# Attention output computed transposed, with V as the stationary tile

## The edit

V with its column of ones (128 x 65) becomes the stationary tile and the unit's probabilities, up to 512 columns, stream in float32, so that the output stands as 64 dimensions plus one row of denominators by up to 512 positions, in one PSUM bank. ScalarE copies it to `o_raw` in two halves and the row of denominators to `den_row`, three copies for each half group. The denominators go by DMA onto 64 partitions, VectorE inverts them, and two more DMAs through DRAM spread the inverses over all partitions; VectorE then multiplies the transposed output into `o_tok`. The store and load of `o_scr` and the eight transposes ahead of the projection go. `q_mx` holds one copy of a group's queries instead of two pairs' worth, V of each group is loaded by itself into one buffer, and the ticks are set anew.

```diff
...
-    "trans_o": [9, 10], "proj_o": [10, 11], "trans_h2": [27],
+    "proj_o": [13, 14], "trans_h2": [27], "gate": [28, 29], "up": [28, 32], "trans_hq": [35, 43],
-    "oT": [7, 9], "h2T": [24], "tanh": [26, 31], "hqT": [34, 42], "prepare": [0, 0, 9, 28, 54, 64, 79],
+    "o": [7, 20, 28, 41], "oT": [8, 13], "h2T": [24], "tanh": [27, 29], "hqT": [34, 41],
-    "normalize": [8, 19, 27, 41],
-    "oT": [8, 9], "residual": [11, 13], "norm2": [13], "quant_h2": [13, 16, 19, 19],
+    "max1": [0, 1, 1, 2, 6, 7, 11, 12], "max0": [20, 20, 22, 22, 28, 31, 32, 37], "invert": [20, 42],
+    "normalize": [45, 50], "qk": [1, 8, 12, 19], "h": [38], "stats1": [19], "norm1": [25], "oT": [11, 13],
+    "residual": [14, 15], "norm2": [16], "quant_h2": [16, 18, 19, 20], "h2T": [23],
-    "x": [9], "dup": [17, 20], "v_store": [25, 28], "v_load": [32], "m1": [19], "m0": [34],
-    "o_store": [13, 21, 39, 40], "o_load": [2], "x_again": [9], "y": [47],
+    "x": [9], "dup_q": [21, 41], "dup_k": [19], "v_store": [24, 28], "v_load": [32, 42], "m1": [19],
+    "m0": [29], "den": [8, 20, 29, 42], "r_store": [24, 45], "r_load": [28, 46], "x_again": [9], "y": [47],
...
...
-        v_pos = area[:, SLOTS * 512:SLOTS * 512 + 4 * VC].rearrange(
-            "p (b g t d) -> p b g t d", b=2, g=2, t=NT)
-        o_tok = area[:, SLOTS * 512 + 4 * VC:]
+        v_pos = area[:, SLOTS * 512:SLOTS * 512 + 2 * VC].rearrange("p (g t d) -> p g t d", g=2, t=NT)
+        o_raw = area[:, SLOTS * 512 + 2 * VC:SLOTS * 512 + 2 * VC + HD].rearrange(
+            "p (g j n) -> p g j n", g=2, j=H // 2)
+        o_tok = area[:, SLOTS * 512 + 2 * VC + HD:]
         tok = sb("tok", [P, 512])
-        o_pos = sb("o_pos", [P, 2, 4, D])
+        r_all = sb("r_all", [P, H // 2, HT])
+        den_row = sb("den_row", [1, 512])
+        den = sb("den", [P, 2, TA])
         t_hi = sb("t_hi", [P, 512], F32R)
         t_lo = sb("t_lo", [P, 512], F32R)
...
-        po = ps("po", [P, 4, D + 1])
+        po = ps("po", [P, 512])
...
-            def dup(p, which):
-                sp.wait_ge(qkhi_ok, p.at(2 * QK, QK + QK * which))
-                if which == 0:
-                    sp.dma_start(q_mx[0:D, p.par, :].bitcast(F32), q_st[0:D, p.par, :].bitcast(F32)).then_inc(dup_in, 16)
-                else:
-                    sp.dma_start(k_st[D:P, p.par, :].bitcast(F32), k_st[0:D, p.par, :].bitcast(F32)).then_inc(dup_in, 16)
+            def dup_q(p, g):
+                at0 = in_register(sp, p.at(2 * QK, QK))
+                at1 = in_register(sp, p.at(20, UNITS * (g + 1) - 20))
+                sp.wait_ge(qkhi_ok, at0)
+                if positive(at1):
+                    sp.wait_ge(st_ok, at1)
+                sp.dma_start(q_mx[0:D, g, :].bitcast(F32),
+                             q_st[0:D, p.par, HD * g:HD * g + HD].bitcast(F32)).then_inc(dupq_in[g], 16)
+            def dup_k(p):
+                sp.wait_ge(qkhi_ok, p.at(2 * QK, 2 * QK))
+                sp.dma_start(k_st[D:P, p.par, :].bitcast(F32), k_st[0:D, p.par, :].bitcast(F32)).then_inc(dupk_in, 16)
...
-            def o_store(p, g, ch):
-                sp.wait_ge(o_ok, p.at(4, 2 * g + ch + 1))
-                for t in range(4):
-                    row = D * g + 32 * ch + TA * t
-                    sp.dma_start(o_scr[p.par, row:row + TA, :].rearrange("a (i d) -> i a d", d=D),
-                                 o_pos[:, ch, t, :]).then_inc(o_out[ch], 16)
...
-            def o_load(p):
...
+            def den_load(p, g, ch):
+                sp.wait_ge(oraw_ok, p.at(12, 6 * g + 3 * ch + 3))
+                sp.dma_start(den[HT * ch:HT * ch + HT, g, :],
+                             den_row[:, :].rearrange("o (n a) -> o n a", a=TA)).then_inc(den_in, 16)
+            def r_store(p, g):
+                sp.wait_ge(rden_ok, p.at(2, g + 1))
+                sp.dma_start(r_scr[g].rearrange("i (t a) -> t i a", a=TA), rden[:, g, :]).then_inc(r_out, 16)
+            def r_load(p, g):
+                at0 = in_register(sp, p.at(32, 16 * g + 16))
+                at1 = in_register(sp, p.at(2, g))
+                sp.wait_ge(r_out, at0)
                 if positive(at1):
-                    sp.wait_ge(o_out[1], at1)
-                if positive(at2):
-                    sp.wait_ge(post, at2)
-                sp.dma_start(o_tok, o_scr[p.par]).then_inc(o_in, 16)
+                    sp.wait_ge(o_ok, at1)
+                for b in range(2):
+                    sp.dma_start(r_all[D * b:D * b + D, :, :],
+                                 r_scr[g].rearrange("(j b) n -> b j n", b=2)[b].unsqueeze(0).to_broadcast(
+                                     [D, H // 2, HT])).then_inc(r_in, 16)
...
-            def evac_oT(p, u):
-                act.wait_ge(oT_ok, p.at(2, u + 1))
+            def evac_o(p, g, ch):
+                act.wait_ge(pv_ok, p.at(20, UNITS * g + CHUNK_END[ch] + 1))
+                if positive(p.at(2, g - 1)):
+                    act.wait_ge(o_ok, p.at(2, g - 1))
+                if positive(p.at(64, 32 * g + 16 * ch)):
+                    act.wait_ge(den_in, p.at(64, 32 * g + 16 * ch))
+                n = HT // 2
+                src = po[0:D, :].rearrange("d (t j b a) -> d b j t a", j=H // 2, b=2, a=TA)
+                for b in range(2):
+                    to = o_raw[D * b:D * b + D, g, :, n * ch:n * ch + n].rearrange("d j (t a) -> d j t a", a=TA)
+                    a.copy(to, src[:, b, :, :, :]).then_inc(oraw_ok, 1)
+                a.copy(den_row[:, :], po[D:D + 1, :]).then_inc(oraw_ok, 1)
+            def split_oT(p, u):
+                act.wait_ge(o_ok, p.at(2, 2))
                 if u == 0:
 
                     if positive(p.at(2, 0)):
@@ -694,7 +728,7 @@
                 else:
 
                     act.wait_ge(proj_ok, p.at(2, 1))
-                a.copy(t_hi[:, :], pF[0][:, :]).then_inc(oThi_ok, 1)
+                a.copy(t_hi[:, :], o_tok[:, 512 * u:512 * u + 512]).then_inc(oThi_ok, 1)
...
-            def normalize(p, g, ch_):
-                dve.wait_ge(pv_ok, p.at(20, UNITS * g + CHUNK_END[ch_] + 1))
-                v.reciprocal(rden[:, :], po[:, :, D]).then_inc(rden_ok, 1)
-                dve.wait_ge(rden_ok, p.at(4, 2 * g + ch_ + 1))
-                if positive(p.at(OOUT, OOUT // 2 * g)):
-                    dve.wait_ge(o_out[ch_], p.at(OOUT, OOUT // 2 * g))
-                v.tensor_tensor(o_pos[:, ch_, :, :], po[:, :, 0:D],
-                                rden[:, :].unsqueeze(2).to_broadcast([P, 4, D]), ALU.mult).then_inc(o_ok, 1)
+            def invert(p, g):
+                dve.wait_ge(den_in, p.at(64, 32 * g + 32))
+                if positive(p.at(32, 16 * g - 16)):
+                    dve.wait_ge(r_out, p.at(32, 16 * g - 16))
+                v.reciprocal(rden[:, g, :], den[:, g, :]).then_inc(rden_ok, 1)
+            def normalize(p, g):
+                dve.wait_ge(r_in, p.at(64, 32 * g + 32))
+                dve.wait_ge(oraw_ok, p.at(12, 6 * g + 6))
+                if positive(p.at(POST_N, POST_Q2 + 2 * POST_Z - POST_N)):
+                    dve.wait_ge(post, p.at(POST_N, POST_Q2 + 2 * POST_Z - POST_N))
+                to = o_tok.rearrange("p (j n) -> p j n", n=P)[:, :, HT * g:HT * g + HT]
+                v.tensor_tensor(to, o_raw[:, g, :, :], r_all[:, :, :], ALU.mult).then_inc(o_ok, 1)
 
             def lo_oT(p, u):
                 dve.wait_ge(oThi_ok, p.at(2, u + 1))
-                v.tensor_tensor(t_lo[:, :], pF[0][:, :], t_hi[:, :].bitcast(F32), ALU.subtract).then_inc(oTlo_ok, 1)
+                v.tensor_tensor(t_lo[:, :], o_tok[:, 512 * u:512 * u + 512], t_hi[:, :].bitcast(F32),
+                                ALU.subtract).then_inc(oTlo_ok, 1)
...
+                    pe.wait_ge(dupq_in[g], p.at(16, 16))
 
                 if positive(p.at(20, k - 1)):
...
+                    last = mm(sT[:, k % 2, o:o + n], k_one[0:D + 1, p.par, ks], q_mx[:, g, q0:q0 + n], start=False, stop=True)
                 last.then_inc(st_ok, 1)
 
             def values(p, g, u):
                 k = UNITS * g + u
-                if k == 0:
-                    pe.wait_ge(v_in, p.at(32, 32))
+                if u == 0:
+                    pe.wait_ge(v_in[g], p.at(16, 16))
                 if u in (0, 3):
 
-                    if positive(p.at(4, 2 * g + u // 3)):
-                        pe.wait_ge(o_ok, p.at(4, 2 * g + u // 3))
+                    if positive(p.at(12, 6 * g + u)):
+                        pe.wait_ge(oraw_ok, p.at(12, 6 * g + u))
                 if u in DIAG:
                     pe.wait_ge(tri_ok, p.at(12, 6 * g + DIAG.index(u) + 1))
                 else:
                     pe.wait_ge(exp_ok, p.at(20, k + 1))
                 for kt, q0, n, o in UNIT[u]:
-                    for i in range(n // P):
-                        t = q0 // P + i
-                        last = mm(po[:, t % 4, :], probs[:, k % SLOTS, o + P * i:o + P * (i + 1)],
-                                  v_pos[:, p.par, g, kt, :], start=(u in (0, 3) and i == 0), stop=(kt == t),
```

(134 more changed lines are left out.)

13 lines of the change are left out of this document (4 added, 9 removed), and 3 rows, old and new, of the table DVE_AT.

## The program it belongs to

```python
def _L0_attn_ref(x, Wq, Wk, Wv, proj_w, proj_b):
    q = jnp.einsum('bxy,iyk->bxik', x, Wq).reshape(h, b, t, hs)      # h, hs = 16, 64; b, t = 4, 1024
    k = jnp.einsum('bxy,iyk->bxik', x, Wk).reshape(h, b, t, hs)
    v = jnp.einsum('bxy,iyk->bxik', x, Wv).reshape(h, b, t, hs)
    wei = jnp.einsum('hbqd,hbkd->hbqk', q, k) * hs ** (-0.5)
    wei = jax.nn.softmax(jnp.where(causal, wei, -jnp.inf), axis=-1)
    out = jnp.einsum('hbqk,hbkd->hbqd', wei, v).reshape(b, t, h * hs)
    return out @ proj_w.T + proj_b
...
h = _layernorm(x, axis=-1) * (1 + ca) + sa
x = x + ga * _L0_attn_ref(h, L0_attn_Wq, L0_attn_Wk, L0_attn_Wv, L0_attn_proj_w, L0_attn_proj_b)
h = _layernorm(x, axis=-1) * (1 + cb) + sb
x = x + gb * _L0_ffn_ref(h, L0_ffn_w_gate, L0_ffn_w_up, L0_ffn_w_down)
```

## Where the time went without the edit

| what | value |
|---|---|
| median of three runs | 1882.05 us (1877.9 to 1885.91) |
| the profiled execution: its time, its span | 1886.72 us, 1884.8 us |
| TensorE matmul busy | 1755.5 us (93%) |
| TensorE weight load busy | 1538.2 us (82%) |
| VectorE, ScalarE, GpSimd busy | 1381.9, 737.8, 271.9 us |
| chain of waits, TensorE's share of the span | 74% |
| 714 to 828 us (114 us): TensorE busy, granted clock | 111.55 us, 1.00 |
| from one pair to the next (same matmul at 811.60 and 865.32 us) | 53.72 us |

### Profiler output for the unedited kernel

One profiled execution on the slowest core, in us unless ns is written; L12 is line 12 of the kernel. 1 busy time (PEld: TensorE's weight loads), 2 busy tenths in 40 slices (PEclk: granted clock), 3 DMA queues, 4 the chain that ended last, 5 costly groups with the idle time before them and its releaser, 6 DMA issues.

```text
span 1884.8 us, 38752 instructions
## 1 busy us (share of the span) xinstructions
PE 1755.5 (93%) x11902; PEld 1538.2 (82%) x11902; DVE 1381.9 (73%) x2871; ACT 737.8 (39%) x1430; POOL 271.9 (14%) x523
## 2 busy tenths in 40 slices
PE   2589999999999999999999999999999999999984
PEld 1378888888888888888888888888888888888873
DVE  4676777777777777777778777777777777778764
ACT  1233343444434344444344444443444444344420
POOL 0011111111111111111111111111111111111110
PEclk7688999999999999999999999999999999999996
DMA  6232332332323223332322332323223332322311
GB/s 146 59 76 76 87 85 58 82 90 76 86 79 92 60 73 89 81 81 79 92 75 60 89 89 77 83 82 88 65 72 89 81 81 78 93 79 56 82 42 32
DMA packets 199834, 147.95 MB, mean 78 GB/s; under 512 B 159992, under 2 KB 174328, under 8 KB 195640
## 3 DMA queue, kind: packets, MB, share of 16 engines
q1 hardware_dynamic: 199736, 147.00, 30.3%
HBM read 75.17 MB, written 37.95 MB: 60 GB/s over the span
## 4 chain that ended last, share of the span: by engine, by line
PE 74%; DMA 9%; DVE 8%; issue 5%; ACT 3%; SPq 1%; DVEq 0%; POOL 0%; ACTq 0%; POOLq 0%
PE po L1135 20%; PE mx L1098 8%; PE sT L1116 7%; DMA k_st<-k_st 7%; PE sT L1117 6%; PE pF L1052 6%; PE pF L1054 5%; PE pF L1053 5%; PE pS L1052 4%; PE pS L1077 3%; PE pS L1054 3%; PE pS L1053 3%; PE mx L1099 2%; PE pF L1153 1%; DVE m_col L864 1%
## 5 line engine op out<-in xcount | busy, mean ns | idle before, releaser
L1135 PEld LDWEIGHTS po<-area 128*128 128x128 f32 x4608 | 583.2, 193 | 19.9 <-POOL area L601 1.1
L1135 PE MATMUL po<-area 128*128 128x65 f32 x4608 | 592.9, 270 | 0.6 <-POOL area L601 0.5
L685 ACT ACTIVATE area<-sT 128x512 f32<-128x512 f32 (+1 forms) x640 | 355.4, 555 | 476.8 <-PE sT L1117 467.8
L864 DVE TENSOR_REDUCE m_col<-mx 128x1 f32<-128x128 f32 (+7 forms) x512 | 379.5, 754 | 214.4 <-PE mx L1099 197.3
L1116 PE MATMUL sT<-q_st,k_st 128*128 128x512 f32 (+3 forms) x768 | 314.3, 409 | 2.2 <-DMA q_mx<-m_rows 2.2
L601 POOL TENSOR_SCALAR_AFFINE_SELECT area<-area 128x128 f32<-128x128 f32 (+1 forms) x384 | 188.2, 497 | 810.3 <-ACT area L685 810.2
L1098 PE MATMUL mx<-k_st,q_st 128*128 128x512 f32 (+3 forms) x768 | 227.6, 363 | 31.8 <-DVE m_col L864 19.3
L1117 PE MATMUL sT<-q_mx,k_one 65*128 65x512 f32 (+3 forms) x768 | 255.4, 349 | 0.0
L670 ACT COPY tok<-pS 128x512 f32<-128x512 f32 x192 | 112.8, 587 | 239.2 <-PE pS L1054 239.2
L1098 PEld LDWEIGHTS mx<-k_st,q_st 128*128 128x128 f32 x768 | 142.4, 193 | 68.0 <-DVE m_col L864 29.3
L1052 PE MATMUL pS<-w_hi,h_hi 128*128 128x512 f32 x384 | 166.1, 433 | 16.1 <-DVE q_st L854 8.3
(11 more groups left out here) (137 smaller groups left out, 2703.9 us busy)
## 6 DMA issues: line engine op xcount, KB each, us to landing
q_mx<-q_st SPq DMA_DIRECT2D x32, 512.0 KB, 4.4
k_st<-k_st SPq DMA_DIRECT2D x32, 512.0 KB, 4.3
v_scr<-tok SPq DMA_DIRECT2D x64, 256.0 KB, 2.0
area<-v_scr SPq DMA_DIRECT2D x64, 256.0 KB, 3.3
o_scr<-o_pos SPq DMA_DIRECT2D x512, 32.0 KB, 1.9
area<-o_scr SPq DMA_DIRECT2D x32, 512.0 KB, 3.5
rows<-mod_scr SPq DMA_DIRECT2D x32, 512.0 KB, 4.6
rows<-mod_scr SPq DMA_DIRECT2D x32, 256.0 KB, 3.8
```

The lines of the kernel that those rows point to most:

```text
L685: a.activation(probs[:, k % SLOTS, 0:UCOLS[u]], sT[:, k % 2, 0:UCOLS[u]], ACT.Exp, scale=SCALE).then_inc(exp_ok, 1)
L864: v.tensor_reduce(m_col[:, g, t:t + 1], src, AX.X, ALU.max, negate=True).then_inc(mxr_ok, 1)
L1135: last = mm(po[:, t % 4, :], probs[:, k % SLOTS, o + P * i:o + P * (i + 1)], v_pos[:, p.par, g, kt, :], start=(u in (0, 3) and i == 0), st ...
```

## On the chip

Slower: a run takes 3.6% more time than it did.

The kernel is slower: 1948.68 us (median of four runs, 1946.32 to 1953.42) against 1882.91 us of the kernel before in the same comparison, a ratio of 1.0355 with a 95% interval of 1.0325 to 1.0386. The prediction was 1844 us.

What follows compares the result with a forecast made beforehand. TensorE was taken to bound the kernel where the change acts, busy 111.55 of 114 us. 1882 us less 64 us gained on TensorE plus 26 us given back at `po` made 1844 us, range 1805 to 1890 us.

Steps and rivals of the forecast that it cites:

- the denominators' three DMAs have some ticks of slack: At the denominators' trip through DMA: its three DMAs have some ticks of slack, with no cost entered in the sum.
- The way to the other side: ScalarE and VectorE keep `po` a microsecond longer at three of four places, 3 us per pair, about 1915 us; slower 0.15.
- TensorE's gain: Product with V and dropped transposes on TensorE: 1.0 us less per pair from each, 2 us together, 64 us in all.
- Its sum for the new product: Product with V after the change: 18 x 0.85 = 15.4 us per pair, against 16.4 us before.
- The wide float32 price: Product with V streaming in float32: 0.42 us per instruction without tail, two instructions per 512 columns, 0.85 us.
- What was given back: `po` is free only after three ScalarE copies: 0.2 us at each of four places, 26 us in all.

## Review

### Why the prediction was wrong

**The cause of the outcome.** The change is slower for two reasons. It lists one split of the keys later in VectorE's queue, behind work that TensorE does not need, and the trip of the denominators (three DMAs, and an inversion on VectorE) makes the attention output come later. The product itself is a little cheaper. Without the trip, and with the ticks of before, the kernel is 19 us faster than before the change, measured with the division left out; to this come 14 us for the trip's own work, 40 us for the later output and 37 us for the split of the keys, less 8 us that other new ticks win back. These add up to 64 of the 66 us that were lost; the comparisons differ by the rest.

**The split of the keys, 37 us.** VectorE splits the next pair's keys in two halves. The change lists the second half a tick later than before, behind 1.2 us of the previous pair's quantisation, and VectorE takes its queue in order. TensorE waits 1.60 to 1.70 us for that half in 30 of 32 pairs, 53.3 us in all against 7.8 us before. Putting this one entry back, and nothing else, brought the kernel from 1948.7 to 1911.6 us. The Trainium skill, Perfetto Trace Analysis, section Tensor Engine Instruction (MATMUL, LD_WEIGHTS), says that ScalarE, VectorE and GpSimd take their instructions strictly in order; the trace agrees, with the key split started at 690.19 us behind three quantisation steps although its keys were there at 688.93 us.

**The trip, 14 and 40 us.** With the DMAs and the inversion left out (and the division with them), and the output chain (split, projection, residual, norm, quantisation) and the split of the keys back at their ticks of before, the kernel took 1865.6 us, 1.1% less than before the change. With the DMAs and the inversion put back there, but nothing waiting for their result and the division still left out, it took 1880.1 us. With the output divided by their result, and for that normalised two and four ticks later, it took 1920.0 us. Most of this last step shows as TensorE's wait for the split output at the output projection, 37.4 us against 4.7 us. VectorE waits only 5.8 us for the inverses, so it is mostly the later place in its list that holds the output back; how early that place could be with the trip in the kernel was not tested.

**The other new ticks, 8 us won back.** With that split of the keys at its old tick in both, the later ticks of the output chain gave 1911.6 us and its old ticks 1920.0 us. Leaving only the DMAs and the inversion out of the changed kernel, with all its ticks, gave 1939.8 us, and TensorE's wait for the keys stayed, 54.0 us. Of the kernels that keep the division, none was as fast as the kernel before, which took about 1884 us beside them.

**The step that failed** is "the denominators' three DMAs have some ticks of slack": the sum puts the trip, and the new ticks that were to give it that slack, at nothing. In place of nothing the runs show 14 us for the trip's own work, 40 us for the output that comes later for it, of which the later ticks of the output chain win back 8 us, and 37 us for the key split that was listed a tick later with them. The prediction asked whether the trip was hidden; it did not set the moved work (the residual, norm and quantisation, up to three ticks later on VectorE, and the key split) against what TensorE waits for. In the trace the output does come later: from the start of a pair's last product with V (659.43 us) to the first of the output projections it takes 18.2 us (677.66 us), where it took 14.1 us (540.31 to 554.37 us) with the two transposing passes included. The residual, which began 3.0 us ahead of the first key split, begins 3.9 us behind it; 4.2 us of these 6.9 us are the later output, the others the key split, which starts 19.2 us behind that product instead of 22.0 us. This lateness alone did not hold up the second key split: with its entry put back, TensorE waits 0.58 us for it, whether the output chain stands at the new ticks or at the old.

**The way to the other side** had ScalarE and VectorE, held in order by the copies and the denominators' DMAs, keep `po`, the output's PSUM bank, for 3 us per pair, and ended at about 1915 us. Its kind of cause was right, an engine's order, but not the place: all waits at the product with V are 28.4 us, 0.9 us per pair, and more than half of those are for GpSimd's mask, which stood in its queue behind the power that it computes for the late norm, 0.43 us in the pair at 685.91 us. With that power back at its old tick the waits for the mask fell from 16.3 to 2.0 us. The largest loss was at the projections. The prediction gave slower by over 0.5% a chance of 0.15.

**TensorE's gain** was right in kind and too large. The prediction had 64 us: 1.0 us per pair for the product and 1.0 us for the transposes. Its sum for the new product has a slip: 18 x 0.85 is 15.3 and not 15.4 us, 3 us over 32 pairs. A full unit with its score matmul went from 1.13 to 1.09 us where 1.08 was forecast, 0.04 us, and less at some other shapes (a half unit that took 0.62 us from 540.31 us takes 0.61 us from 659.43 us), so about 0.7 us per pair as an estimate from these rows; the eight transposes had taken 0.11 us each from start to start (four from 551.72 to 552.16 us), 0.9 us per pair, and 0.2 us of waits. In the kernel without the DMAs and with the old ticks, TensorE is busy 1713.7 us instead of 1755.5 us, 42 us or 1.3 us per pair. Where the remaining 0.3 us per pair went was not followed further; that kernel still waits 20.6 us for the key split and 8.8 us for the copied denominators. The wide float32 price, 0.85 us for 512 columns from a single group of rows, held: the 1.09 us less the score matmul's 0.23 us are 0.86 us. The Trainium skill, FP8 and Floating Point Precision, section TensorE Precision Notes, gives a true float32 matmul four passes; the trace is in line with that, since a 512-column matmul in reduced float32 takes 0.23 us from one start to the next, and 0.86 us are 3.7 times that. There was luck in the reading: the prediction took four matmuls of 592 ns for the only wide float32 ones of the trace, but eight more of their kind just ahead of them took 988 ns each, with a granted clock of 1.00 in both stretches (10.5 to 16.5 and 17.0 to 18.7 us).

**What was given back** at ScalarE's copies was forecast at 26 us; the product's wait for the copied row of denominators, the last of the three copies, is 10.4 us, and leaving that copy out of the kernel with the old ticks and no trip gave 10.8 us. This step was sound and counted more against the change than these rows show.

**A cost that the prediction did not have** is TensorE's clock. In the changed kernel a pair's 1.70 us wait is at times followed by a stretch at the lower of the two levels. Two stretches of 12 us around such a wait (columns: stretch, its length, busy us of TensorE, weight load, VectorE, ScalarE and GpSimd, granted clock, share and rate of DMA):

```profile
858.00:870.00 12.00, 10.28 (x46) 7.21 (x45) 7.47 (x18) 4.16 (x9) 2.97 (x6) 0.86 0.37 83
690.00:702.00 12.00, 10.12 (x51) 7.77 (x52) 7.99 (x19) 5.38 (x12) 3.50 (x6) 1.00 0.48 110
```

The timelines of TensorE show the same score matmul in both, 1.00 us from its start to the next in the first and 0.52 us in the second:

```profile
863.08 1.20 PE L1168 MATMUL sT<-q_st,k_st 128*128 128x256 f32 x1
864.08 0.42 PE L1169 MATMUL sT<-q_mx,k_one 65*128 65x256 f32 x1
...
693.61 0.68 PE L1168 MATMUL sT<-q_st,k_st 128*128 128x256 f32 x1
694.13 0.28 PE L1169 MATMUL sT<-q_mx,k_one 65*128 65x256 f32 x1
```

With the wait cut to 0.58 us by the earlier key split, no 50 us stretch between 200 and 1800 us was below 1.00, where 12 of 32 had been, and TensorE's busy time was 13.3 us less. With the DMAs left out at the new ticks, where the wait stays at 1.70 us, 17 of 32 were below; in the other kernels, the one before included, 1 to 3 were. That this difference is the clock alone is an inference from these rows; no run held the clock and changed the rest. Why the wait is followed by the lower level in some pairs and not in others stays open.

### What to carry to other kernels

Where engines take long lists in order and several items of work are interleaved, a change that delays one chain must be priced by what this chain now stands ahead of, not only by whether the delay itself is hidden: look up for each moved block which instruction of the bounding engine waits for the item behind it. A normalisation that needs a trip through DMA has to be priced by what its later result holds up, beside its own work; here about 19 us of gain were measured without the trip and without the division, and 66 us were lost with them. When a change arrives with new places for many instructions, test these places one by one: a single entry was worth 37 of the 66 us.

### What the runs showed of the hardware

A wait of 1.70 us in TensorE's otherwise dense stream was in some pairs followed by a stretch at half rate (a score matmul of 256 columns at 1.00 us instead of 0.52 us), which touched 12 of 32 stretches of 50 us; with the wait cut to 0.58 us by the earlier key split it touched none, and three in the kernel without the DMAs and with the old ticks, which has the same wait of 0.58 us. With the DMAs left out at the new ticks, and the wait at 1.70 us, it touched 17. A float32 matmul with a 65-column stationary tile and 512 streaming columns costs the same as four with a 128-column stationary tile and 65 streaming columns to within 0.04 us, 1.09 against 1.13 us with the matmul behind it. A DMA of 2 KB from one partition onto 64 took 1.8 us to land, and one of 128 KB that spreads the inverses over 64 partitions 3.1 us:

```profile
r_all<-r_scr SPq DMA_DIRECT2D x128, 128.0 KB, 3.1
...
den<-den_row SPq DMA_DIRECT2D x128, 2.0 KB, 1.8
```
